# Fifth norm and router logits inside the mixer's pipeline; routing beside the shared expert; listing in four slots of several tiles

## The edit

The fifth norm, its transposes and the 16 router logits of batch b are put into the mixer's pipeline, three batches behind; the normed rows are stored to DRAM there. The shared stage and the routing stage become one: TensorE loads the normed rows back and runs the shared expert, adding `H` by a matmul with the identity, while VectorE ranks and tables the routing and, between pieces of it, multiplies the gate of one batch (`gated`). The one-hot lists are made two tiles at a time in the first expert step and eight at a time in the second, with four buffers each, in unrolled loops.

```diff
+        ln1, ln2, ln4, ln5 = (Moments(f"ln{n}") for n in (1, 2, 4, 5))
+        z5 = take(TT * D).rearrange("p (t d) -> p t d", d=D)
+        z5T = take(KC * S).rearrange("p (k t) -> p k t", k=KC)
+        W_R = take(KC * E5).rearrange("p (k e) -> p k e", k=KC)
...
+            for b in range(B):
+                sp.wait_ge(ln5.normed, b + 1)
+                sp.dma_start(z_dram[b * S:(b + 1) * S, :].rearrange("(t p) d -> p t d", p=P), z5).then_inc(z5_out, 16)
+            sp.wait_ge(z5_out, 16 * B)
...
+                if p >= 2:
+                    ln5.pool(pool, p - 2)
                 if p + 2 < B:
                     ln1.pool(pool, p + 2)
                 if p >= 1:
                     tail_sums(p - 1)
+            ln5.pool(pool, B - 2)
             tail_sums(B - 1)
+            ln5.pool(pool, B - 1)
...
+            def turn_5(b):
+                pe.wait_ge(ln5.normed, b + 1)
+                if b + 3 <= B:
+                    pe.wait_ge(z4T_ready, b + 3)
+                else:
+                    pe.wait_ge(wo_read, b * 2 + 2)
+                for t in range(TT):
+                    for k in range(KC):
+                        mm = pe.transpose(ps[:, k, t * P:(t + 1) * P], z5[:, t, k * P:(k + 1) * P], ident)
+                mm.then_inc(z5_turned, 1)
+            def logits(b):
+                c = ring_logits(b)
+                pe.wait_ge(z5T_ready, b + 1)
+                pe.wait_ge(ring_kept, c - 3)
+                for t in range(TT):
+                    for k in range(KC):
+                        mm = pe.matmul(ps[:, 2 + c % 4, t * E5:(t + 1) * E5], z5T[:, k, t * P:(t + 1) * P], W_R[:, k, :], start=(k == 0), stop=(k == KC - 1))
+                mm.then_inc(ring_done, 1)
...
-                    if t == 2 and b + 1 < B:
-                        turn_1(b + 1)
+                    if t == 2 and b >= 3:
+                        turn_5(b - 3)
                     for m in range(MF):
                         mm = pe.matmul(ps[:, 6 + t // 2, (t % 2) * D:(t % 2 + 1) * D], fT[:, m, t * P:(t + 1) * P], W_2[:, m, :],
                                        start=(m == 0), stop=(m == MF - 1))
                     if t % 2:
                         mm.then_inc(down_done, 1)
+                if b + 1 < B:
+                    turn_1(b + 1)
...
                 if i >= 1:
                     kvr(i - 1)
+                if i >= 3:
+                    logits(i - 3)
                 if i >= 2:
                     out(i - 2)
             turn_4(B - 1)
             kvr(B - 1)
-            out(B - 2)
-            out(B - 1)
+            for b in range(B - 3, B):
+                turn_5(b)
+                logits(b)
+                if b + 1 < B:
+                    out(b + 1)
...
+            def norm_5(b):
+                if b >= 1:
+                    act.wait_ge(z5_turned, b)
+                    act.wait_ge(z5_out, 16 * b)
+                ln5.act(act, b, z5, rows_of(b))
+            def keep_z5(b):
+                act.wait_ge(z5_turned, b + 1)
+                if b >= 1:
+                    act.wait_ge(ring_done, ring_logits(b - 1) + 1)
+                act.activation(z5T, ps[:, 0:KC, :], ACT.Copy).then_inc(z5T_ready, 1)
+            def keep_logits(b):
+                c = ring_logits(b)
+                act.wait_ge(ring_done, c + 1)
+                act.activation(logits5[:, b * TT * E5:(b + 1) * TT * E5], ps[:, 2 + c % 4, 0:TT * E5], ACT.Copy).then_inc(ring_kept, 1)
...
+                if i >= 3:
+                    norm_5(i - 3)
                 if 1 <= i and i + 1 < B:
                     norm_1(i + 1)
+                if 3 <= i < B:
+                    keep_z5(i - 3)
                 if i + 1 < B:
                     keep_z1(i + 1)
                 if 1 <= i <= B:
...
                     keep(i - 1, 1)
                     gap_clamps(i - 1)
                     keep(i - 1, 2)
+                if i >= B:
+                    keep_z5(i - 3)
+                if i >= 3:
+                    keep_logits(i - 3)
...
                     hh = rows_of(b)[:, 2 * h:2 * h + 2, :]
                     dve.tensor_tensor(hh, ps[:, h, :].rearrange("p (t d) -> p t d", d=D), hh, ALU.add).then_inc(wo_read, 1)
+                dve.wait_ge(wo_read, b * 2 + 2)
+                ln5.dve(dve, b, rows_of(b))
...
+            def dve_list(self, dve):
+                K, N, G = self.K, self.N, self.G
+                for q in range(NT // G):
+                    s, tiles = q % 4, slice(q * G, (q + 1) * G)
+                    if q >= 4:
+                        dve.wait_ge(self.listed, q - 3)
+                    dve.tensor_tensor(self.hot_lo[:, s], countb[:, 0:P].unsqueeze(1).unsqueeze(1).to_broadcast((P, G, K, P)),
+                                      self.lo[:, tiles, :].unsqueeze(3).to_broadcast((P, G, K, P)), ALU.is_equal)
+                    dve.tensor_tensor(self.hot_hi[:, s], countb[:, 0:N].unsqueeze(1).unsqueeze(1).to_broadcast((P, G, K, N)),
+                                      self.hi[:, tiles, :].unsqueeze(3).to_broadcast((P, G, K, N)), ALU.is_equal).then_inc(self.hot_ready, 1)
+                dve.wait_ge(self.listed, NT // G)
...
+                K, N, G = self.K, self.N, self.G
+                for q in range(NT // G):
+                    s = q % 4
+                    act.wait_ge(self.hot_ready, q + 1)
+                    act.activation(self.hot_t[:, s, :, :, 0, :], self.hot_hi[:, s], ACT.Copy, scale=row_of)
+                    for g in range(G):
+                        t = q * G + g
+                        ins = act.activation(self.hot_t[:, s, g, :, 1, :], self.hot_hi[:, s, g], ACT.Copy, scale=tile_of[:, t:t + 1])
+                    ins.then_inc(self.hot_scaled, 1)
...
+            def pe_list(self, pe):
+                K, N, G = self.K, self.N, self.G
+                pe.wait_ge(self.placed, NT * self.E // 512)
+                for bank in self.listing:
+                    pe.matmul(ps[:, bank, 0:N], zerob, countb[:, 0:N], start=True, stop=False, skip_group_check=True)
+                for q in range(NT // G):
+                    s = q % 4
+                    pe.wait_ge(self.hot_scaled, q + 1)
+                    for g in range(G):
                         for k in range(K):
                             for c in range(2):
-                                mm = pe.matmul(ps[:, 4 + c, 0:N], self.hot_lo[:, s, k, :], self.hot_t[:, s, k, c, :], start=False, stop=False,
-                                               skip_group_check=True)
-                        mm.then_inc(self.listed, 1)
+                                mm = pe.matmul(ps[:, self.listing[c], 0:N], self.hot_lo[:, s, g, k, :], self.hot_t[:, s, g, k, c, :],
+                                               start=False, stop=False, skip_group_check=True)
+                    mm.then_inc(self.listed, 1)
...
-        d5 = Dispatch("moe", E5, K5)
+        d5 = Dispatch("moe", E5, K5, 2, 1, 5, (1, 5))
...
+            def fetch(b):
+                if b >= 2:
+                    sp.wait_ge(zr_turned, b - 1)
+                sp.dma_start(zr[:, b % 2], z_dram[b * S:(b + 1) * S, :].rearrange("(t p) d -> p t d", p=P)).then_inc(zr_in[b % 2], 16)
+            sp.dma_start(e_bias, a["e_bias"].to_broadcast((P, E5))).then_inc(w5_in, 16)
+            fetch(0)
+            for dst, name in ((W_SG, "w_sg"), (W_SU, "w_su"), (W_SD, "w_sd"), (before, "before"), (row_of, "row_of")):
+                sp.dma_start(dst, a[name]).then_inc(w5_in, 16)
+            fetch(1)
+            sp.dma_start(consts, a["consts"].to_broadcast((P, 1280))).then_inc(w5_in, 16)
+            for b in range(2, B):
+                fetch(b)
+            for dst, name in ((W_GU, "w_gu"), (W_D, "w_d")):
+                sp.dma_start(dst, a[name]).then_inc(wx5_in, 16)
             sp.wait_ge(wx5_in, 32)
...
+        def pe_route5(pe):
+            def turn(b):
+                pe.wait_ge(zr_in[b % 2], 16 * (b // 2 + 1))
+                if b:
+                    pe.wait_ge(zrT_ready, b)
+                for t in range(TT):
+                    for k in range(KC):
+                        mm = pe.transpose(ps[:, (1, 5)[k], t * P:(t + 1) * P], zr[:, b % 2, t, k * P:(k + 1) * P], ident)
+                mm.then_inc(zr_turned, 1)
+            def gate_up(b):
+                pe.wait_ge(zrT_ready, b + 1)
+                for m in range(KC):
+                    if b:
+                        pe.wait_ge(silu_done, b * 2 - 1 + m)
+                    for k in range(KC):
+                        mm = pe.matmul(ps[:, GATE[m], :], W_SG[:, k, m * P:(m + 1) * P], zrT[:, b, k, :], start=(k == 0), stop=(k == KC - 1))
+                    mm.then_inc(gate_done, 1)
+                    if b:
+                        pe.wait_ge(sh_ready, b * 2 - 1 + m)
+                    for k in range(KC):
+                        mm = pe.matmul(ps[:, UP[m], :], W_SU[:, k, m * P:(m + 1) * P], zrT[:, b, k, :], start=(k == 0), stop=(k == KC - 1))
+                    mm.then_inc(up5_done, 1)
```

(262 more changed lines are left out.)

117 lines of the change are left out of this document (50 added, 67 removed).

## What the kernel has to compute

```python
h = token_embedding_and_attention_and_mlp(x)                # B, S, D = 8, 512, 256
h = h + rwkv_mix(layernorm(h))                              # the "mixer"
h = h + moe(layernorm(h))                                   # fifth norm, then 16 experts, 4 picks, and a shared expert
h = h + linear_attention(layernorm(h))
h = h + top1_experts(layernorm(h))                          # 32 experts, 1 pick

def moe(z):                                                 # z: 4096 x 256
    scores = sigmoid(z @ router.T); sc = scores + e_bias    # 16 logits a token
    # best 2 of 4 groups by the sum of their two best sc, then the best 4 experts of those
    # weights = scores of the four, divided by their sum, times 2.5
    routed = sum(weight_k * expert_k(z))                    # expert: silu(z@g.T) * (z@u.T) @ d.T
    shared = silu(z @ sg.T) * (z @ su.T) @ sd.T             # hidden width 256
    return routed + shared
```

## Where the time went without the edit

| | before |
|---|---|
| profiled execution | 2132.75 us |
| span of the profile | 2130.7 us |
| granted TensorE clock, mean | 0.864 |
| PE busy | 1692.0 us (79%) |
| DVE busy | 1255.1 us (59%) |
| ACT busy | 903.7 us (42%) |
| POOL busy | 598.2 us (28%) |

### Its profile

How to read it: one execution, slowest core, us unless ns; L and a number is a source line. 1 busy time by engine, 2 the same in 40 slices (tenths; PEclk the granted TensorE clock), 3 DMA queues, 4 the chain that set the end, 5 groups by cost and what they waited for, 6 DMA issues and landing times. The chain is left out here.

```text
span 2130.7 us, 28852 instructions
## 1 busy us (share of the span) xinstructions
PE 1692.0 (79%) x7776; PEld 1047.5 (49%) x7777; DVE 1255.1 (59%) x2322; ACT 903.7 (42%) x1672; POOL 598.2 (28%) x729
## 2 busy tenths in 40 slices
PE   5859999999957999999479437999945899729980
PEld 3522333333324565655256225777733677618870
DVE  4658777777822588887744694333334777471222
ACT  3626777777742655555411135222212444222210
POOL 4520000000000123231110003665537774005425
PEclk9978999999988999999679757999977999855555
DMA  3532222221120000000041001444543331134334
GB/s 104 169 123 61 55 56 58 61 56 52 44 72 1 0 1 0 0 1 0 1 177 39 10 0 54 155 147 147 145 131 89 90 97 53 34 98 114 116 86 155
DMA packets 101498, 151.99 MB, mean 71 GB/s; under 512 B 17245, under 2 KB 81885, under 8 KB 100573
## 3 DMA queue, kind: packets, MB, share of 16 engines
q1 hardware_dynamic: 82206, 98.42, 14.1%
q0 software_dynamic: 19200, 52.45, 9.3%
HBM read 97.99 MB, written 52.43 MB: 71 GB/s over the span
## 5 line engine op out<-in xcount | busy, mean ns | idle before, releaser
L576 DVE TENSOR_REDUCE arena<-ps 128x2 f32<-128x1024 f32 x256 | 304.0, 1220 | 72.7 <-PE ps L400 67.7
L536 ACT ACTIVATE arena<-ps 128x512 f32<-128x512 f32 x512 | 290.7, 599 | 120.2 <-PE ps L421 112.7
L1402 POOL DMA_INDIRECT arena<-z_dram,arena x208 | 199.5, 959 | 158.1 <-PE ps L1412 90.2
L421 PE MATMUL ps<-arena 99*128 99x512 bf16 x512 | 192.8, 388 | 9.3 <-ACT arena L536 4.1
L400 PE MATMUL ps<-arena 96*128 96x512 bf16 x512 | 161.0, 398 | 18.7 <-DMA arena<-split_dram 16.4
L421 PEld LDWEIGHTS ps<-arena 99*128 99x128 bf16 x512 | 48.7, 96 | 209.4 <-ACT arena L536 155.7
L1419 ACT ACTIVATE arena<-ps 128x512 f32<-128x512 f32 x104 | 62.2, 598 | 187.8 <-PE ps L1412 187.8
L1774 POOL DMA_INDIRECT arena<-y_dram,arena x128 | 128.9, 1007 | 42.9 <-issue 35.4
L1678 PE MATMUL ps<-arena 128*128 x576 | 138.1, 383 | 0.5 <-issue 0.5
L431 PE MATMUL ps<-arena 128*32 128x512 f32 x1024 | 137.3, 608 | 1.1 <-ACT arena L536 1.0
L908 PE MATMUL ps<-arena 128*128 128x256 f32 x512 | 118.9, 393 | 18.9 <-ACT arena L985 18.9
(11 more groups left out here) (260 smaller groups left out, 3372.5 us busy)
## 6 DMA issues: line engine op xcount, KB each, us to landing
y_dram<-arena SPq DMA_DIRECT2D x104, 256.0 KB, 2.2
arena<-split_dram SPq DMA_DIRECT2D x384, 64.0 KB, 2.2
split_dram<-arena SPq DMA_DIRECT2D x8, 1536.0 KB, 5.4
z_dram<-arena SPq DMA_DIRECT2D x16, 512.0 KB, 2.9
arena<-in_w_gu SPq DMA_DIRECT2D x1, 4096.0 KB, 16.0
out<-arena SPq DMA_DIRECT2D x16, 256.0 KB, 2.5
arena<-z_dram,arena POOLq DMA_INDIRECT x208, 2.8
arena<-y_dram,arena POOLq DMA_INDIRECT x160, 2.8
```

What stands on the lines that cost most here:

```text
L421: pe.matmul(ps[:, 4 + c % 2, :], k6[0:QROWS, r, h, kt * P:(kt + 1) * P], q6[0:QROWS, r, h, :], start=True, stop=True).then_inc(s2_done, 1)
L536: act.activation(pT[:, kt % 2, h, :], ps[:, 4 + c % 2, :], ACT.Exp).then_inc(exp_done, 1)
L576: dve.tensor_reduce(nmax[:, qt, 2 * hp:2 * hp + 2], ps[:, 2 * hp:2 * hp + 2, :], AX.X, ALU.max, negate=True).then_inc(max_done, 1)
L1402: pool.indirect_dma_start(out=self.x[:, s, n, :], out_offset=None, in_=self.source, in_offset=bass.IndirectOffsetOnAxis(ap=self.at[:, s, n ...
```

## A guess before measuring

The prediction took the kernel between mixer and experts to be bound by one engine at a time. It summed 2136 - 57 (merged stage) + 30 (mixer) - 5 (second listing) = 2104 us, range 2074 to 2130 us.

## Timing with the edit

Change in run time: -1.8%.

The kernel takes 2095.39 us (median of four runs, 2094.82 to 2097.58) against 2135.53 us for the kernel before, timed beside it: a ratio of 0.9824, 95% interval 0.981 to 0.9839, or 40 us less. The profiled span went from 2130.7 to 2093.6 us.

A forecast was written before the change was run, and what follows sets the result against it.

The forecast's parts named there:

- a merged stage: Between mixer and experts: shared expert, routing and first listing take about 168 us instead of some 225, a gain of 57.
- a mixer 30 us longer: In the mixer: 16 us for logits and transposes in five batches, plus a closing chain of about 14 us.
- a second listing 5 us shorter: In the second listing: eight tiles to a step and no loop give perhaps 5 us.
- VectorE's routing now lies beneath TensorE's shared expert: Between mixer and experts: VectorE's 58 us of routing and 11 us of gate products fit beneath TensorE's 114 us.
- The overlap's own losses: TensorE waits about 10 us for tables, 10 for first loads, a few for first pieces; listing starts at about 127.
- The identity matmuls: In the shared expert: 32 new TensorE matmuls of the down projection's shape take 12 us.
- the 114 of the forecast: TensorE's shared-expert work: gate, up and down 93 us, transposes about 9, identity matmuls 12; 114 us in all.
- The step that failed: In the mixer's steady part: TensorE is busy 57.33 of 60 us, so added logits and transposes cost 16 us.
- The mixer's end: After the mixer's loop: the last norm, its transposes and logits stand in a chain of about 14 us.

## Looking back

### Why the prediction was right in its sum and wrong in several of its terms

The forecast was 2104 us, from a merged stage (shared expert, routing and first listing) 57 us shorter, a mixer 30 us longer and a second listing 5 us shorter; measured were 2095.4 us and, in the trace, 54.5, 19.4 and 1.9 us.

- **Main cause: VectorE's routing now lies beneath TensorE's shared expert.** This step was right. With everything else left in place but the routing put behind all gate products, the stage grew from 171.8 to 213.2 us and the launch to 2133.4 us, 1.0007 of the kernel before (0.9994 to 1.0019). So 41.4 of the stage's 54.5 us are the overlap. The Trainium skill says in Perfetto Trace Analysis, Optimization Strategy, that where the most contended engine changes with time, interleaving such stretches may pay; the trace agrees, with the 41.4 us.
- **The overlap's own losses were nearly as forecast.** TensorE was to wait about 10 us for the first loads and waited 10.8; it was to wait about 10 us for the tables and waited 11.4, for a gate product that stands behind them; the listing was to start 127 us into the stage and ScalarE scaled its first list at 128.7; it was to last about 40 us and lasted 43.1. Not foreseen was that VectorE first waits 20.0 us for TensorE's count. No run put the count earlier, so what that would give is open. The routing alone takes 61.3 us and 41 of them were gained: the last gate product moved from 108.7 us into the stage (routing put behind) to 123.7, most of that by the 11.4 us wait.
- **The identity matmuls were undersized.** They were put at 12 us, as 32 records of the down projection's row, but that row has two records for each matmul written. By their own row they were busy 19.1 us; the next group starts 0.44 us behind each of the 32, which makes 14 us. The listing's start moved little, as TensorE was busy 111.5 us in all up to its first listing matmul, against the 114 of the forecast.
- **The step that failed: in the mixer's loop TensorE is busy 57.33 of 60 us, so added matmuls are paid almost whole, 16 us for five batches.** They cost nothing: up to the seventh of VectorE's eight reciprocals, one a batch, the mixer took 414.1 us before and 413.8 after, and with seven eighths of that work taken out again the period of a batch stayed at 47.59 us (47.54 with it). TensorE was not what set the period. It waited for ScalarE in each batch and ran some stretches below full clock, and both took the new work in: from 750 to 988 us it stood idle 17.3 us before and 8.7 after, so its busy time rose by only 8.6 us (220.7 to 229.3) for some 11 us of new matmuls. The one window of 60 us that the forecast read was fuller than the 238 us around it. In the changed kernel VectorE too stood waiting for other engines there, 30 of 238 us, which points to a chain of waits through several engines behind the 47.6 us; no run isolated it. Moving the first norm's transposes, alone, in the kernel before gave 1.0006 (0.999 to 1.0022), so that edit by itself did not make room. The Trainium skill warns in Perfetto Trace Analysis, Identifying the Most-Contended Engine, that matmul busy time is a poor measure of how near TensorE is to its limit, and names weight-load busy time beside the share of peak work instead; in the window that the forecast read, weight loads were busy 34.26 of 60 us, and the trace agrees in that the added matmuls cost nothing.
- **The mixer's end was undersized: 14 us forecast, 19.7 measured.** From the last reciprocal to the next stage it became 13.8 us longer by the chain of the last norm, transposes and logits, as forecast. Another 5.9 us lie ahead of that reciprocal and were not in the sum: the transposes and logits of the sixth batch stand ahead of the seventh batch's output projection, for which VectorE waited 8.4 us and not 3.9, and the seventh's statistics, 1.8 us, lie on VectorE's path.
- **The second listing was oversized: 5 us forecast, 1.9 measured.** With one tile to a step in both listings, loops still unrolled, the two stages together grew by 5.3 us only, and the second was back at the 49.1 us of the kernel before.

By size: the loop's 16 us that were not lost, less 6 more at the mixer's end, 2.5 less from the merged stage, 3 less from the second listing and 1.3 us in the experts, leave the launch about 3 us under the forecast. Of the other 5 to 6 us, 1.5 came ahead of the mixer, where the change does nothing, and 3 are there because the sum started from a median of 2136 us and the profiled execution of the kernel before took 2132.75. That the sum came within 9 us is thus in part luck: its largest error was met by smaller ones the other way.

### What to carry to other kernels

Two stages that keep different engines busy are worth merging: the gain is the shorter one's time less the waits that the new order brings, and every point at which one engine needs the other is a place to look for such a wait (here 20.0 us of one engine and then 11.4 of the other). Matmul busy time near the whole of a window doesn't say that TensorE sets the period: look for its repeated waits for another engine, since work put there can be free. Price the drain of a pipeline apart from its loop; here the drain was the whole of the mixer's 19.4 us.

### What the hardware showed that was not expected

- With more TensorE work, TensorE's other matmuls were quicker. In 780 to 1000 us the down projections averaged 394 ns before and 381 ns after; the granted clock of 810 to 870 us went from 0.97 to 1.00 (of 2.4 GHz) as the waits grew shorter. With most of the new work taken out they were at 387 ns, and 930 to 988 us had 0.97 again. The row before, then after (busy us, mean ns, idle before):

```profile
L908 PE MATMUL ps<-arena 128*128 128x256 f32 x320 | 74.4, 394 | 15.0 <-ACT arena L985 15.0
```

```profile
L957 PE MATMUL ps<-arena 128*128 128x256 f32 x320 | 71.2, 381 | 8.7 <-ACT arena L1056 8.7
```

- Two tiles in one ScalarE instruction save a fixed part: 128x576 scalings start 0.67 us apart, a 128x1152 one is followed after 1.14 us, so one instruction fewer saves 2 x 0.67 - 1.14 = 0.20 us; 16 of them would make 3.2 of the 3.5 us that the grouping gave in the first listing's stage. The Trainium skill gives about 93 ns as ScalarE's data-access overhead per instruction on SBUF in Perfetto Trace Analysis, Optimizing Scalar/DVE Operations, and says that grouping can help when the engine is saturated; the trace agrees in the direction, and the whole saving measured here, 0.20 us an instruction, is about twice that figure.
